# Softmax denominators of a decoder layer: two running totals for each sum, one of them kept by DMA adds, and a denominator that shares the score banks

**Profile.** One profiled execution on the slowest core, in us unless ns is written; L12 is line 12 of the kernel. 1 busy time (PEld: TensorE's weight loads), 2 busy tenths in 40 slices (PEclk: granted clock), 3 DMA queues, 4 the chain that ended last, 5 costly groups with the idle time before them and its releaser, 6 DMA issues. The chain is left out here.

```text
span 3549.0 us, 63639 instructions
## 1 busy us (share of the span) xinstructions
PE 3203.9 (90%) x19253; PEld 1267.4 (36%) x19254; DVE 2145.8 (60%) x4127; ACT 1682.7 (47%) x3230; POOL 1860.5 (52%) x698
## 2 busy tenths in 40 slices
PE   6998998999989999999999999999999999777391
PEld 3444444444433333333333333333333333133150
DVE  4433433443457777777677776777777777167246
ACT  4222222222205666566566665656656666545012
POOL 2010010100026878779788787878878878733304
PEclk9999999999979999999999999999999999899695
DMA  5032140230361511221121122123112111053356
GB/s 181 30 136 71 48 157 32 86 126 24 114 186 52 166 46 40 67 67 46 43 72 46 38 69 50 39 65 76 43 41 70 46 37 46 23 194 125 139 174 207
DMA packets 192753, 294.73 MB, mean 83 GB/s; under 512 B 37311, under 2 KB 105841, under 8 KB 190770
## 3 DMA queue, kind: packets, MB, share of 16 engines
q1 hardware_dynamic: 179858, 244.67, 23.5%
q0 software_dynamic: 12576, 45.95, 3.8%
HBM read 174.92 MB, written 114.84 MB: 82 GB/s over the span
## 5 line engine op out<-in xcount | busy, mean ns | idle before, releaser
L1094 ACT ACTIVATE prob<-ps_score 128x512 f32<-128x512 f32 (+4 forms) x2432 | 1195.1, 567 | 640.9 <-PE ps_score L1009 510.6
L1125 DVE TENSOR_REDUCE part_cross<-ps_max 128x1 f32<-128x400 f32 (+1 forms) x2048 | 1040.6, 567 | 305.9 <-PE ps_max L992 301.0
L938 POOL TENSOR_TENSOR prob_sum<-prob_sum,prob 128x2048 f32<-128x2048 f32 x224 | 1014.9, 4531 | 35.5 <-ACT prob L1094 18.7
L992 PE MATMUL ps_max<-ks,qs 96*128 96x400 f16 (+5 forms) x2816 | 952.8, 342 | 18.7 <-DMA qs<-qc_scratch 16.2
L1009 PE MATMUL ps_score<-qs,ks 97*128 97x512 f16 (+4 forms) x2432 | 859.4, 368 | 39.6 <-DMA qs<-max_row 15.5
L1028 PE MATMUL ps_y<-prob,vs 128*32 128x512 f32 (+4 forms) x4864 | 613.4, 577 | 7.8 <-ACT prob L1094 4.2
L938 POOL TENSOR_TENSOR prob_sum<-prob 128x2048 f32<-128x2048 f32 x112 | 508.3, 4539 | 164.6 <-ACT prob L1094 164.6
L992 PEld LDWEIGHTS ps_max<-ks,qs 96*128 96x128 f16 x2816 | 273.0, 97 | 784.6 <-DVE part_cross L1125 412.5
L1125 DVE TENSOR_REDUCE part_self<-ps_max 128x1 f32<-128x512 f32 (+3 forms) x768 | 395.3, 552 | 211.1 <-PE ps_max L995 109.4
L1009 PEld LDWEIGHTS ps_score<-qs,ks 97*128 97x128 f16 (+1 forms) x2432 | 239.0, 99 | 295.0 <-ACT prob L1094 98.7
L603 DVE SCALAR_TENSOR_TENSOR strips<-ps,b_heads,strips 128x512 f16<-128x512 f32 (+1 forms) x160 | 110.2, 703 | 198.0 <-ACT strips L509 197.7
(11 more groups left out here) (242 smaller groups left out, 4017.6 us busy)
## 6 DMA issues: line engine op xcount, KB each, us to landing
ks<-kc_scratch SPq DMA_DIRECT2D x51, 400.2 KB, 5.8
rec<-rec_scratch SPq DMA_DIRECT2D x256, 64.0 KB, 2.1
qs<-qc_scratch SPq DMA_DIRECT2D x102, 128.0 KB, 7.2
vs<-vc_scratch SPq DMA_DIRECT2D x17, 768.0 KB
kc_scratch<-strips SPq DMA_DIRECT2D x32, 400.2 KB, 3.3
vc_scratch<-v_out SPq DMA_DIRECT2D x48, 256.0 KB, 2.3
qs<-q_scratch SPq DMA_DIRECT2D x96, 128.0 KB, 5.1
ks<-k_scratch SPq DMA_DIRECT2D x48, 256.0 KB, 4.9
```

What stands on the lines that cost most here:

```text
L938: pool.tensor_tensor(total, so_far, prob[:, s % PROBS], ALU.add).then_inc(prob_added, 1)
L992: last = pe.matmul(bank[:, 0:n_k], qs[a][p][0:HL, c, h, t * P:(t + 1) * P], ks[a][p][0:HL, h, k0:k0 + n_k], start=True, stop=True)
L1094: act.activation(prob[0:k, s % PROBS, h, f:BANK], ps_score[0:k, n % RING, f:BANK], ACT.Exp, scale=SCALE / WEIGHT ** 2).then_inc(prob_ready, 1)
L1125: dve.tensor_reduce(part[a][:, u, i:i + 1], bank[:, 0:n_k], AX.X, ALU.max).then_inc(max_done, 1)
```

**Starting point.**

- time, median of 3 runs: 3544.65 us (3542.41 to 3547.39)
- profiled execution, own time: 3550.68 us
- its span in the trace: 3549.0 us
- granted TensorE clock, mean: 0.952
- PE busy: 3203.9 us (90%)
- VectorE busy: 2145.8 us (60%)
- ScalarE busy: 1682.7 us (47%)
- GpSimd busy: 1860.5 us (52%)

**Task.**

```python
# x: (4, 1024, 512), ctx_512: (4, 1601, 256), 16 heads of 32
q, k, v = heads(x @ Wq + bq), heads(x @ Wk + bk), heads(x @ Wv + bv)
att = einsum('bhqd,bhkd->bhqk', q, k) * scale            # causal mask
y = einsum('bhqk,bhkd->bhqd', softmax(att), v)
qc, kc, vc = heads(x @ Wcq + bcq), heads(ctx_512 @ Wck + bck), heads(ctx_512 @ Wcv + bcv)
attc = einsum('bhqd,bhkd->bhqk', qc, kc) * scale         # 1601 keys, no mask
y = y + einsum('bhqk,bhkd->bhqd', softmax(attc), vc)
x = layernorm(x + y @ Wp + bp)
```

**Patch.** Each of the four sums of a group now has a fixed plan of roles for its steps. The exponentials of a step with role p or d are written straight into the running total of GpSimd or of the DMA; a P tile is added to the first by GpSimd, a D tile (128 x 2048 float32) to the second by an accumulating DMA that GpSimd issues, and an N tile is multiplied by ones directly. TensorE then makes one product by ones for each total and for each N tile: 9 for four heads in a group. The denominators take a turn in the three score banks instead of a bank of their own, and the maxima get a fourth bank. What is left of a group after step 38 is done in the first slots of the next group, and after the last group in a short tail. GpSimd adds 22 tiles a group (21 before), six of them narrower, and issues seven DMA adds; the ring of `prob` has 7 slots instead of 8. The scaling of y stays on GpSimd.

```diff
-        RING = 3
+        RING, SCORES = 4, 3
         ps_max = ctx.enter_context(nc.psum_tensor("ps_max", [P, RING, BANK], F32))
-        ps_score = ctx.enter_context(nc.psum_tensor("ps_score", [P, RING, BANK], F32))
+        ps_score = ctx.enter_context(nc.psum_tensor("ps_score", [P, SCORES, BANK], F32))
         ps_y = ctx.enter_context(nc.psum_tensor("ps_y", [P, BANK], F32))
-        ps_den = ctx.enter_context(nc.psum_tensor("ps_den", [P, BANK], F32))
...
-        PROBS, ADD_SLOTS = 8, 2
+        PROBS = 7
         prob = sb("prob", [P, PROBS, HG, BANK], F32)
-        prob_sum = sb("prob_sum", [P, ADD_SLOTS, HG, BANK], F32)
+        pool_sum, dma_sum = ([sb(f"{n}{a}", [P, HG, BANK], F32) for a in range(2)] for n in ("pool_sum", "dma_sum"))
...
+        weigh_slot = [s + 1 for s in range(STEPS)]
+        PLAN = {(0, CROSS): "pdPPDPPDPNDPP", (0, SELF): "pPPP",
+                (1, CROSS): "pdPPDPPDPNDPP", (1, SELF): "pdPPDPPP"}
+        role = [PLAN[c, a][kt] for c, a, kt, *_ in steps]
+        sums = {"p": pool_sum, "P": pool_sum, "d": dma_sum, "D": dma_sum}
+        pool_adds = [s for s in range(STEPS) if role[s] == "P"]
+        dma_adds = [[s for s in range(STEPS) if role[s] == "D" and sum_of[s] % 2 == a] for a in range(2)]
+        in_ring = [s for s in range(STEPS) if role[s] not in "pd"]
...
+        def home(s):
+            if role[s] in "pd":
+                return sums[role[s]][sum_of[s] % 2]
+            return prob[:, in_ring.index(s) % PROBS]
...
+            of_sum = [s for s in range(STEPS) if sum_of[s] == n]
+            latest = min([i for i in range(STEPS) if sum_of[i] == n + 2] + [STEPS + i for i in range(STEPS) if sum_of[i] == n + 2 - SUMS]) - 1
+            found = [(weigh_slot[s], (s,)) for s in of_sum if role[s] == "N"]
+            for letters, delay in (("pP", 3), ("dD", 4)):
+                of = tuple(s for s in of_sum if role[s] in letters)
+                if of:
+                    found.append((min(latest, weigh_slot[of[-1]] + (delay if len(of) > 1 else 0)), of))
+            found = [(max(slot for slot, _ in found), of) for _, of in found]
+            for slot, of in sorted(found):
                 if terms:
                     before, slot_before = terms[-1]
                     slot = max(slot, slot_before + (sum_of[before[0]] != n))
-                terms.append((tuple(of), slot))
-                s += len(of)
+                terms.append((of, slot))
...
+        term_slot = [slot for _, slot in terms]
+        den_slot = [term_slot[i] for i in last_term]
+        add_slot = [s + 0 * (role[s] == "D") for s in range(STEPS)]
+        copy_slot = [weigh_slot[last_step[n]] for n in range(SUMS)]
+        rec_slot = [den_slot[n] + 2 for n in range(SUMS)]
+        scale_slot = [den_slot[n] + 6 for n in range(SUMS)]
+        SLOTS = STEPS
+        LATE = max(scale_slot) + 1 - STEPS
...
+        def item(s, h):
+            return s * HG + h + sum(slot % STEPS < s for slot in den_slot)
+        def den_item(n):
+            return (den_slot[n] % STEPS + 1) * HG + sum(slot % STEPS < den_slot[n] % STEPS for slot in den_slot)
+        ITEMS = STEPS * HG + SUMS
...
+        def wait_bank(pe, g, i):
+            m, back = user_before(i, ITEMS, SCORES), 0
+            if m < 0:
+                if isinstance(g, int) and g == 0:
+                    return
+                m, back = m + ITEMS, 1
+            if isinstance(at[m], tuple):
+                s, h = at[m]
+                pe.wait_ge(prob_ready, (g - back) * PROB_COUNT + (s * HG + h + 1))
+            elif not (isinstance(g, int) and g - back - den_slot[at[m]] // STEPS < 0):
+                pe.wait_ge(den_copied, (g - back - den_slot[at[m]] // STEPS) * SUMS + (at[m] + 1))
...
             body(0, 0, True)
-            with eng.Fori(0, (G - 2) // 2) as i:
+            body(1, 1, True)
+            with eng.Fori(1, G // 2 - 1) as i:
+                body(2 * i, 0, True)
                 body(2 * i + 1, 1, True)
-                body(2 * i + 2, 0, True)
+            body(G - 2, 0, True)
             body(G - 1, 1, False)
+            body(G, 0, False, late=True)
...
+            def add(g, s):
+                c, a, kt, f, *_ = steps[s]
+                k, total = keys(a, kt), sums[role[s]][sum_of[s] % 2]
                 pool.wait_ge(prob_ready, g * PROB_COUNT + (s + 1) * HG)
-                total = prob_sum[:, q % ADD_SLOTS]
-                if s == first_step + 1:
-                    so_far = prob[:, first_step % PROBS]
-                    if not (isinstance(g, int) and g == 0 and q < ADD_SLOTS):
-                        m = user_before(q, len(added), ADD_SLOTS)
-                        pool.wait_ge(den_done, g * TERMS + (added[m] + 1 - (TERMS if m < 0 else 0)))
+                if role[s] == "P":
+                    j = pool_adds.index(s)
+                    pool.wait_ge(pv_done, g * STEPS + (opening(s) + 1))
+                    if not (isinstance(g, int) and g == 0 and j == 0):
+                        pool.wait_ge(pool_added, g * len(pool_adds) + j)
+                    pool.tensor_tensor(total[0:k, :, f:BANK], total[0:k, :, f:BANK], home(s)[0:k, :, f:BANK], ALU.add)\
+                        .then_inc(pool_added, 1)
                 else:
-                    so_far = total
-                    pool.wait_ge(prob_added, g * ADDS + j)
-                pool.tensor_tensor(total, so_far, prob[:, s % PROBS], ALU.add).then_inc(prob_added, 1)
+                    j, adds = dma_adds[a].index(s), len(dma_adds[a])
+                    pool.wait_ge(pv_done, g * STEPS + (opening(s) + 1))
+                    if not (isinstance(g, int) and g == 0 and j == 0):
+                        pool.wait_ge(dma_added[a], g * (16 * adds) + 16 * j)
+                    pool.sem_inc(dma_begun, 1)
+                    pool.dma_start(total[0:k, :, f:BANK], home(s)[0:k, :, f:BANK], accum_op=ALU.add)\
+                        .then_inc(dma_added[a], 16)
...
+                n = item(s, h)
+                wait_bank(pe, g, n)
+                last = pe.matmul(ps_score[0:k, n % SCORES, f:BANK], ks[a][p][0:HL + 1, h, kt * P:kt * P + k],
...
-                    last = pe.matmul(ps_den[h * DH:(h + 1) * DH, f:BANK], const.ones[0:k, :], term[0:k, h, f:BANK],
+                    last = pe.matmul(ps_score[h * DH:(h + 1) * DH, den_item(n) % SCORES, f:BANK], const.ones[0:k, :], term[0:k, h, f:BANK],
...
+                    if not late:
+                        scores(g, p, s, 0)
+                    some(1, 6)
+                    if not late:
+                        scores(g, p, s, 1)
+                    some(2, 6)
+                    if not late:
+                        scores(g, p, s, 2)
+                    some(3, 6)
+                    for step, group in due(weigh_slot, s, g, late):
+                        weigh(group, p if step < s else 1 - p, step)
+                    some(4, 6)
+                    if not late:
+                        scores(g, p, s, 3)
+                    some(5, 6)
+                    for i, group in due(term_slot, s, g, late):
+                        add_term(group, i)
+                    some(6, 6)
```

More of the change, by code:

```diff
@@ L672, in softmax_attention_stage @@
         score_psum, prob_ready, pv_done = sem("score_psum"), sem("prob_ready"), sem("pv_done")
-        prob_added, den_done = sem("prob_added"), sem("den_done")
+        pool_added, dma_begun, den_done = sem("pool_added"), sem("dma_begun"), sem("den_done")
+        dma_added = [sem(f"dma_added{a}") for a in range(2)]
         y_copied, den_copied = sem("y_copied"), sem("den_copied")
@@ L684, in softmax_attention_stage @@
         TURN_DELAY = 7
-        TERM_STEPS = 4
-        ADD_DELAY = 6
         def maxima(c, a):
@@ L743, in softmax_attention_stage, with opening @@
         last_step = [max(s for s in range(STEPS) if sum_of[s] == n) for n in range(SUMS)]
-        def whole(s):
-            c, a, kt, *_ = steps[s]
-            return keys(a, kt) == P and not (a == SELF and kt * P >= c * BANK)
+        weigh_slot = [s + 1 for s in range(STEPS)]
[6 more added lines that the diff above has]
+        in_ring = [s for s in range(STEPS) if role[s] not in "pd"]
+        def opening(s):
+            return max(i for i in range(s + 1) if role[i] == role[s].lower())
+        def home(s):
+            if role[s] in "pd":
+                return sums[role[s]][sum_of[s] % 2]
+            return prob[:, in_ring.index(s) % PROBS]
         terms = []
         for n in range(SUMS):
[L753 to L758, removed]
+            of_sum = [s for s in range(STEPS) if sum_of[s] == n]
[7 more added lines that the diff above has]
+            for slot, of in sorted(found):
                 if terms:
@@ L772, in softmax_attention_stage, with due @@
         last_term = [max(i for i in range(TERMS) if sum_of[terms[i][0][0]] == n) for n in range(SUMS)]
[L773 to L780, removed]
+        term_slot = [slot for _, slot in terms]
[6 more added lines that the diff above has]
```

(123 more changed lines are left out.)

36 lines of the change are left out of this document (7 added, 29 removed).

**Forecast.** The prediction took TensorE to set the pace in the softmax stage. It summed 84 + 20 - 30 = 74 us of gain and forecast 3470 us, between 3405 and 3565.

**Outcome.** The edit saved 3.6% of the run time.

| | before | after |
|---|---|---|
| time, median | 3544.67 us (3542.41 to 3547.39) | 3418.52 us (3411.21 to 3420.20) |
| ratio | | 0.964 (0.9623 to 0.9657) |
| span of the profiled execution | 3549.0 us | 3418.6 us |
| PE busy | 3203.9 us | 3078.8 us |

The changed kernel is 126 us faster. Lines of its page: span, busy time by engine, and the accumulating DMAs with their size and median time from issue to landing.

A forecast was written before the change was run, and what follows sets the result against it.

The forecast's parts named there:

- the largest term: Softmax stage, TensorE: fewer products by ones, 242.5 us before and an estimated 158 us after, about 84 us less work.
- sized at 20 us: Softmax stage: carried-over tails give back part of TensorE's idle time, about 55 us in the stage; 20 us counted.
- the 30 us for waits on the accumulating DMAs and the shared bank: Softmax stage: 30 us lost to waits for accumulating DMAs and for the score bank that a denominator holds.
- 8 to 10 us against 8.5 us: Softmax stage: an accumulating DMA takes perhaps 8 to 10 us, while a D tile comes every three steps, 8.5 us.
- The strongest way to the other side: Cross sums: accumulating DMAs of 13 us end some 5 us late, 160 us of waits, time 3600 us; slower had chance 0.20.

**Why the time fell by 126 us, and what the prediction had right and wrong.**

The forecast was 3470 us, between 3405 and 3565, faster with 0.74. The kernel took 3418.5 us. The direction, the engine and the largest term were right. The forecast gain of 74 us was too small: one part of the change was missing from the sum, and two terms had the wrong size. That the time stayed within the range is in part luck, as nothing in the forecast allowed for the missing part.

**The main cause: fewer products by ones on TensorE, 86.4 us of its work.** The forecast said that TensorE sets the pace and that it loses 84 us of products by ones. It lost 86.4 us (242.5 to 156.1). That this is time and not merely busy time is shown by the kernel in which six products a group were put back, in place of adds, with the rest of the change kept: 96 products in all cost 91.5 us, 0.95 us each, and TensorE's busy time rose by 90.0 us with its idle time unchanged. The change took 128 products away, many of them narrow; together they were as much busy time as 80 full ones, and so are worth 76 us at this price and 86 us at the 1.08 us of busy time. This price holds with the rest of the change in place; without it the totals gave 34 us, as told below.

**The fourth maxima bank was not in the sum at all.** The forecast counted the banks only for what the shared score bank could cost. With three maxima banks instead of four the changed kernel took 3470.8 us, so the bank is worth 52 us: TensorE's weight loads for the maxima then waited 423.3 us for VectorE in 1300 us, and 303.5 us with four. The trace of the kernel before held this wait too (347.2 us). TensorE counts as busy meanwhile: with three banks and the same products it was busy for 47.2 us more (3126.0 against 3078.8). The forecast read only its busy share. The size of the hidden wait does not give the price: with the group tails run out as in the old kernel, four banks took 128 us from this wait (470.4 to 342.6) and gave only 22 us.

**The carried tails were sized at 20 us, as idle time of TensorE that they give back.** With each group's tail run out before the next group, and the maxima spread as in the old kernel, it took 3486.6 us, 68 us more. The tails gave little old idle time back: over the whole run TensorE was idle for 345.1 us before and 339.8 after. What they do is to keep the totals from adding idle time, for with the tails run out it was 388.5. TensorE then waits 44.6 us for GpSimd's totals, and the changed kernel 8.2, which is some 36 of the 68 us. A part of these waits stands at the end of a group: a total that takes in the last tiles must wait for their adds, while the old kernel multiplied these tiles directly. A larger part stands at the total of a group's first sum: GpSimd waits for reciprocals where two groups meet (115.1 us in 1300, against 41.2 with carried tails) and comes late to the next adds. The old kernel's GpSimd waited there as well (134.2 us), but its totals took four tiles each, and its TensorE waited 1.8 us for them. So tails in the next group belong to totals over a whole sum. The rest of the 68 us isn't assigned to a wait.

**Of the 30 us for waits on the accumulating DMAs and the shared bank some 10 came, at one place.** The forecast gave a DMA 8 to 10 us against 8.5 us between two of them. It took 7.6 us in the median and 6.9 at the least, and in 1300 us of the stage none appears among TensorE's waits. Once, while a 10 MB DMA cleared a scratch buffer and the DMA engines were full, TensorE stood 10.4 us behind a late transfer of denominators, and the old kernel's did not. The strongest way to the other side needed 13 us for every accumulating DMA; the longest took 23.8 us, but only three of 112 had to wait for the one before them. On moving data over this path the Trainium skill (DMA: Bandwidth & Descriptors, section "Anatomy of one DMA — SWDGE (gpsimd) path") gives about 2 us fixed plus the bytes at 436 GB/s; for 1.05 MB that is an estimate of 4.4 us for a plain copy. The accumulating DMA here is 3.2 us longer; no run shows a plain copy of that size beside it.

**The parts don't add.** Products at 76 to 86, bank 52 and tails 68 make some 200 us, not 126. With the tails run out, the old spread of the maxima and three maxima banks the totals, with the denominators in the score banks, gave 34 us (3508.7). TensorE's busy time fell there by 63.8 us (3203.9 to 3140.1) and not by 86.4: it came sooner to products that wait for a maxima bank, and the weight loads' wait for VectorE grew to 470.4 us in 1300 from 347.2. Its idle time rose by 22.6 us (345.1 to 367.7). The largest new waits were those for GpSimd's totals, 29.3 us in the whole run against 9.7, and one of 16.5 us while the scratch buffer was cleared. Carried tails, with an even spread of the maxima, gave 38 us more on top (3470.8), and the fourth bank 52 more (3418.5). In the other order the bank gave 22 (3486.6) and the tails 68. Each part keeps what another one frees from being lost to a wait, so a price holds only beside the others. The totals are where the work goes away; the bank and the tails let it become time. What the bank or the tails would give without the totals was not measured.

**Left open.** The accumulating DMAs were not taken out alone, nor were the denominators' turn in the score banks and the shorter ring of `prob`. About half of the 68 us of the tails is not assigned to a wait, and what TensorE's clock has in it was not separated.

**What to carry to other kernels.**

When TensorE is busy for 97% of a stage, first take work from it, and then look at what its weight loads wait for: this hidden wait tells which engine may hold the gain back and where another PSUM bank can help, though not by how much. A running total saves products only if its last add has time to land, so let the tail of one group run inside the next one. When a part is undone to price it, put back with it what the old kernel did to live without it: running the tails out cost 87 us here at first, and 19 of them were a collision with the maxima's new spread. Look through the whole stage, too, and not only its even middle: beside a single DMA of 10 MB the changed kernel stood for 10.4 us once.

**What the runs showed of the hardware.**

An accumulating DMA of 128 x 2048 float32 from SBUF to SBUF lands in 7.6 us in the median, and GpSimd is busy for 0.91 us to issue it (101.5 us for 112), a fifth of the 4.53 us of its own add.

Once in two groups, which is one pass of the loop, TensorE stands still for nothing that the profile shows, and the clock is low behind it. The cause of this stop was not looked for. Windows of the changed kernel in the order start:end, length; PE, PEld, VectorE, ScalarE, GpSimd busy; clock, DMA share, GB/s; then score products of TensorE's timeline:

```profile
2012.00:2018.00 6.00, 2.74 (x28) 1.45 (x28) 3.84 (x8) 1.38 (x5) 5.59 (x3) 1.00 0.61 123
2018.00:2020.00 2.00, 1.48 (x10) 0.69 (x13) 0.88 (x2) 1.05 (x3) 0.00 (x0) 0.85 0.41 132
2020.00:2026.00 6.00, 6.00 (x27) 1.59 (x20) 2.96 (x6) 3.40 (x7) 1.26 (x1) 0.50 0.72 169
2026.00:2032.00 6.00, 6.00 (x37) 1.97 (x35) 4.87 (x11) 4.28 (x8) 1.85 (x1) 0.98 0.81 187
```

```profile
2018.52 0.39 PE L1050 MATMUL ps_score<-qs,ks 97*128 97x512 f16 x1 [3.78 <-issue]
...
2023.29 0.63 PE L1050 MATMUL ps_score<-qs,ks 97*128 97x512 f16 x1
...
2027.01 0.38 PE L1050 MATMUL ps_score<-qs,ks 97*128 97x512 f16 x1
```

After 3.78 us idle the clock is at half (1.2 of 2.4 GHz) from 2020 to 2026 us, and a score product takes 0.63 us instead of 0.38. The Trainium skill (TensorE: Matmul & The Clock Gate, section "What's actually happening") gives 1.2 GHz for the idle state and 2.4 GHz for the busy one, and the trace agrees with 0.50 and 1.00 for whole windows. VectorE has such a stop too: 4.31 us behind its reciprocal in the kernel whose tails were run out, with three maxima banks and the even spread. TensorE waited for it there.
